# Attention's loops over groups written out, and the opening rotations given to VectorE

### What does this kernel compute?

```python
# layer 0: x (2, 1024, 256), G = H = 4, D = 128
q = einsum("bim,ghmd->bghid", x, w_aq); k = einsum("bim,gmd->bgid", x, w_ak); v = einsum("bim,gmd->bgid", x, w_av)
q, k = _rope(q), _rope(k)            # even*cos - odd*sin, even*sin + odd*cos
s = einsum("bghid,bgjd->bghij", q * m, k * m) - INF * mask
o = einsum("bghij,bgjd->bghid", softmax(s), v)
x = x + ga * einsum("bghid,ghdm->bim", o, w_ao)
# layer 1: H = 16, DN = 128, DR = 64
q_pe, k_rope = apply_rope(q_pe, cos, sin), apply_rope(k_rope, cos, sin)
scores = einsum("bqhd,bkhd->bhqk", concat(q_nope, q_pe), concat(k_nope, k_rope)) * scale + mask
out = einsum("bhqk,bkhd->bqhd", softmax(scores), v)
x = x + ga * out.reshape(bs, seq_len, H * DV) @ wo
```

### What was edited?

All four engines' loops over the groups in attention are written out (8 passes of straight code in each layer in place of 3 iterations of two passes and two more). VectorE rotates all opening heads (`START_DVE` 4 to 5 in layer 0, 2 to 4 in layer 1); the key is among them, so the line that picks its operand changes. GpSimd rotates none of them; it waits until all are done and then makes the two ahead, as before in number.

```diff
-START_DVE = (4, 2)
+START_DVE = (5, 4)
...
# TensorE; ScalarE and GpSimd alike
-                with pe.Fori(0, G - 1) as g:
+                for g in range(G):
                     for b in range(B):
-                        group(g, b, False)
-                for b in range(B):
-                    group(G - 1, b, b == B - 1)
+                        group(g, b, g == G - 1 and b == B - 1)
...
# VectorE
-                    q, r = QT[:, HEADS[L][c], 0:HALF], rope_v[:, c % 2]
+                    q, r = QT[:, HEADS[L][c], 0:HALF] if HEADS[L][c] < HG else K0[0], rope_v[:, c % 2]
...
-                v.wait_ge(s["qk"], mine[0])
                 v.sem_inc(s["qk"], len(mine))
...
-                with v.Fori(0, G - 1) as g:
+                for g in range(G):
                     for b in range(B):
-                        group(g, b)
-                for b in range(B):
-                    group(G - 1, b, last=True)
+                        group(g, b, last=(g == G - 1))
...
# GpSimd
-                for c, m in enumerate(HEADS[L][:np_ - START_DVE[L]]):
-                    roped(0, 0, m, c, 0)
+                pool.wait_ge(s["qk"], np_)
                 for c in range(AHEAD):
                     roped(0, 1, HEADS[L][c], np_ + c)
```

More of the change, by code:

```diff
@@ L769, in attention @@
                     exponent(0, 0, h, h)
-                with act.Fori(0, G - 1) as g:
+                for g in range(G):
                     for b in range(B):
-                        group(g, b, False)
-                for b in range(B):
-                    group(G - 1, b, b == B - 1)
+                        group(g, b, g == G - 1 and b == B - 1)
             act.wait_ge(s_wm, 32)
@@ L1283, in attention @@
                     pool.wait_ge(s["wqs"], 1)
-                for c, m in enumerate(HEADS[L][:np_ - START_DVE[L]]):
-                    roped(0, 0, m, c, 0)
+                pool.wait_ge(s["qk"], np_)
                 for c in range(AHEAD):
                     roped(0, 1, HEADS[L][c], np_ + c)
-                with pool.Fori(0, G - 1) as g:
+                for g in range(G):
                     for b in range(B):
-                        group(g, b, False)
-                for b in range(B):
-                    group(G - 1, b, b == B - 1)
+                        group(g, b, g == G - 1 and b == B - 1)
             copies("A")
```

### What does the profiler show before the change?

How to read it: one execution, slowest core, us unless ns; L and a number is a source line. 1 busy time by engine, 2 the same in 40 slices (tenths; PEclk the granted TensorE clock), 3 DMA queues, 4 the chain that set the end, 5 groups by cost and what they waited for, 6 DMA issues and landing times.

```text
span 2266.9 us, 31433 instructions
## 1 busy us (share of the span) xinstructions
PE 2046.8 (90%) x9802; PEld 1283.2 (57%) x9802; DVE 1107.1 (49%) x2519; ACT 908.1 (40%) x2179; POOL 1017.3 (45%) x855
## 2 busy tenths in 40 slices
PE   8799999999999999997679999999999997988884
PEld 5555555555555556565445555555555556876662
DVE  4633433333343334344665656556656564763335
ACT  2143434344334334345444544444444442223331
POOL 1244444454545363602165443454435502667773
PEclk9899999999999999999689999999999998999997
DMA  6000000000000000000000000000000005029996
GB/s 226 10 1 1 22 0 2 0 22 1 2 1 22 1 1 0 1 28 0 0 1 1 1 1 1 1 2 1 1 1 1 1 15 177 20 69 241 244 243 172
DMA packets 47418, 86.85 MB, mean 38 GB/s; under 512 B 7728, under 2 KB 34352, under 8 KB 46640
## 3 DMA queue, kind: packets, MB, share of 16 engines
q1 hardware_dynamic: 34992, 68.26, 8.8%
q0 software_dynamic: 12288, 16.79, 4.4%
HBM read 67.86 MB, written 17.17 MB: 38 GB/s over the span
## 4 chain that ended last, share of the span: by engine, by line
PE 51%; issue 19%; POOL 17%; DVE 6%; DMA 4%; ACT 2%; SPq 1%; POOLq 0%; DVEq 0%; ACTq 0%
PE sco L465 13%; PE ps L517 10%; PE ps L506 7%; PE ps L450 6%; PE ps L540 5%; POOL big L1247 3%; POOL rtv L1245 3%; POOL rtv L1243 3%; POOL rtv L1241 3%; DMA routed_sum<-big,toku 3%; POOL routed_sum L1351 2%; PE ps L426 2%; PE ps L521 1%; PE ps L529 1%; POOL big L1344 1%
## 5 line engine op out<-in xcount | busy, mean ns | idle before, releaser
L1241 POOL TENSOR_TENSOR rtv<-big,att 128x512 f32<-128x512 f32 (+1 forms) x134 | 170.9, 1275 | 693.6 <-ACT big L746 682.3
L506 PEld LDWEIGHTS ps<-ident,big 128*128 128x128 f32 x2304 | 273.3, 141 | 191.2 <-issue 142.4
L740 ACT ACTIVATE big<-rtv,nmax 128x128 f32<-128x128 f32 (+7 forms) x256 | 198.1, 774 | 383.8 <-DVE nmax L935 383.8
L506 PE MATMUL ps<-ident,big 128*128 128x128 f32 x2304 | 328.0, 275 | 15.4 <-ACT big L740 10.6
L960 DVE COPY PTs<-ps 128x512 f32<-128x512 f32 x216 | 147.7, 684 | 359.8 <-PE ps L506 359.3
L465 PE MATMUL sco<-hT,big 128*128 128x512 f32 (+3 forms) x768 | 297.3, 508 | 17.0 <-issue 16.5
L517 PE MATMUL ps<-PTs,att 128*128 128x512 f32 x576 | 294.8, 593 | 0.0
L740 ACT ACTIVATE big<-Ss,nmax 128x128 f32<-128x128 f32 (+7 forms) x256 | 197.9, 773 | 185.8 <-DVE nmax L935 184.8
L935 DVE CUSTOM_DVE_ANT_0 rtv<-sco,rtv 128x128 f32<-128x128 f32 (+7 forms) x256 | 192.8, 753 | 110.9 <-PE sco L465 109.6
L935 DVE CUSTOM_DVE_ANT_0 Ss<-sco,rtv 128x128 f32<-128x128 f32 (+7 forms) x256 | 191.3, 747 | 64.5 <-PE sco L465 49.8
L465 PEld LDWEIGHTS sco<-hT,big 128*128 128x128 f32 x768 | 130.5, 193 | 136.0 <-issue 113.9
(11 more groups left out here) (200 smaller groups left out, 2942.1 us busy)
## 6 DMA issues: line engine op xcount, KB each, us to landing
att<-in_we SPq DMA_DIRECT2D x64, 496.0 KB, 3.9
routed_sum<-big SPq DMA_DIRECT2D x2, 2176.0 KB, 16.6
vbig<-routed_sum SPq DMA_DIRECT2D x8, 512.0 KB, 8.6
big<-in_wmod SPq DMA_DIRECT2D x2, 1536.0 KB, 8.5
att<-in_we SPq DMA_DIRECT2D x64, 48.0 KB, 4.2
att<-in_wq SPq DMA_DIRECT2D x4, 640.0 KB, 4.0
h_rows<-big SPq DMA_DIRECT2D x17, 128.0 KB, 1.7
X<-in_x SPq DMA_DIRECT2D x1, 2048.0 KB, 12.0
```

The source lines that it names most:

```text
L506: last_ = tr(ptp[c % 2][:, h * P:(h + 1) * P], Pr[:, i % 2, h, j * P:(j + 1) * P], ident[:])
L740: af(Pr[:, i % 2, j, 0:(i + 1) * P], Ss[c % 2][:, 0:(i + 1) * P], ACT.Exp, scale=-1.0, bias=nmax[:, c % 2:c % 2 + 1], accum_out=rsum[:, i ...
L1241: gp.tensor_tensor(r[lo:P, 0, :], q[lo:P], rope[lo:P, 0, w], ALU.mult).then_inc(s["ropem"], 1)
```

### What were the times without the change?

| what | value |
|---|---|
| median time of three executions | 2274.8 us |
| the profiled execution: its own time, its span | 2268.73 us, 2266.9 us |
| busy PE / DVE / ACT / POOL | 90% / 49% / 40% / 45% of the span |
| granted TensorE clock, share of full speed | 0.966 |
| layer 0: projection copies of ScalarE end; VectorE's rotations end; first scores start | 88.03 (first), 96.61 (fifth); 107.90; 108.09 us |
| layer 0: GpSimd's two rotations ahead; its copy of the values; first product with the values | 96.75 to 101.43+1.59 and 108.07 to 112.09+1.28; 113.82+1.04; 118.09 us |
| layer 1: first projection copy ends; VectorE's rotations end; first scores start | 1132.77; 1149.11; 1149.27 us |
| layer 1: GpSimd's last rotation ahead ends; its copy of the values; first product with the values | 1156.95; 1157.29+0.61; 1158.04 us, 0.61 us of wait before it, put down to POOL |
| TensorE busy in layer 1, 1160 to 1345 us | 174.96 of 185 us |

### What happened to the run time?

New time over old: 0.9917, so faster.

The kernel after the change takes 2255.93 us (median of six runs, 2252.74 to 2264.25); the kernel before took 2275.78 us in six (2272.71 to 2282.37). The ratio is 0.9917, with a 95% interval of 0.9893 to 0.9941: 19.9 us less.

The account below looks back on a forecast made before the run. TensorE sets attention's pace (174.96 of 185 us busy in layer 1), so only stops of all engines or late first scores count. Loop turns 15 us plus openings 5 us, 20 off 2274.8, give 2255 us, range 2249 to 2263.

Parts of the forecast that it names:

- A turn of the loop stops everything, four times, 15 us: Attention loops, both layers: turns cost about 2.8 and 3.75 us in layer 0, 4 and 4.7 in layer 1; 15 us.
- The straight passes run no faster than those in the loop: Attention passes: existing straight ones run at the pace of those inside the loop, so writing out otherwise brings and costs nothing.
- the turn stops all engines: Attention loops: only what stops all engines, or delays first scores, is worth time; four turns counted as 15 us.
- VectorE's rotations at 0.69 us once GpSimd is silent, first scores 5.2 us earlier: Layer 0's opening: VectorE operations take 0.69 us alone against 1.64 beside GpSimd; first scores at 102.9 instead of 108.09.
- GpSimd gives part of it back; 3.5 us are left in layer 0 and 1.7 in layer 1: Openings: GpSimd's later rotations and copied values hold the first product, leaving about 3.5 and 1.7 us, together 5.
- The way to the other side: All passes: fetching longer straight code costs 1.5 us in each of 16, 24 us against 20, giving 2279; slower: 0.02.

### Why was the prediction right in sum, with three of its terms off?

The main cause of the 19.9 us is that four turns of a hardware loop (branches from its end back to its start) are gone, at each of which TensorE and VectorE stopped side by side. With the loops written out alone the kernel took 2257.49 us against 2275.75, ratio 0.9924; with the opening rotations moved alone it took 2272.41, ratio 0.9987. The prediction was 2255 us, 15 of 20 us from the loops and 5 from the openings, and 2255.93 was measured.

**A turn of the loop stops everything, four times, 15 us.** Right in sum: the stretches with the turns are 15.2 us shorter in the trace. In layer 0 the two long steps lost 2.89 and 3.82 us, as forecast (2.8 and 3.75). In layer 1, 4.7 was read for the second turn and 4 given to the first; the first lost 2.49 and the second 5.01, so the first was sized too high by 1.5 us. TensorE's first scores behind the four turns of the kernel before show what the sum had no term for (start, duration, the time it stood):

```profile
348.71 1.12 PE L465 MATMUL sco<-big 128*128 128x256 f32 x4 [1.89 <-issue]
585.48 1.86 PE L465 MATMUL sco<-big 128*128 128x256 f32 x4 [1.91 <-issue]
1338.08 1.13 PE L465 MATMUL sco<-hT,big 128*128 128x256 f32 x4 [2.55 <-issue]
1522.14 2.07 PE L465 MATMUL sco<-hT,big 128*128 128x256 f32 x4 [2.83 <-issue]
```

Behind the second turn of each layer the same scores take 1.86 and 2.07 us in place of 1.12 and 1.13: the granted clock was 0.50 there (586 to 589 and 1522.1 to 1525 us) and 1.00 behind the first turns (349 to 352 and 1338 to 1341 us). So the dear turns were those that TensorE left at the lower clock level, and in layer 1 the prediction took one of these as its measure for the other.

**The straight passes run no faster than those in the loop.** This step failed by about 1 us. It came from comparing passes in the loop with the two behind it in one kernel. Written out everywhere, a pass of layer 1 takes 90.52 us, where it took 90.76 in the loop and 90.84 across its exit; in layer 0 it is 116.90 against 116.97. These small terms, 1.0 us together, filled most of what the first turn of layer 1 lacked.

**Where the turn's time lies.** The prediction said that the turn stops all engines. Four runs narrow that to two: TensorE and VectorE. With TensorE's loop alone written out the time stayed (ratio 0.9991), with VectorE's alone too (1.0004), and with both 0.9920, as with all four 0.9924, so what the turns of ScalarE and GpSimd cost does not show. With TensorE's gone, VectorE's branch stands on both sides of 2.92 us in the chain, and TensorE waits 2.62 us for the maximum; with VectorE's gone, TensorE stands 3.30 us itself. That these microseconds are the fetching of the loop's first instructions again is what the transfers suggest, not what a run isolates: in the kernel before, the 5 us around the first turn hold one instruction transfer on one queue and two on the other, in the straight kernel none, and the packets of the whole run fell from 82 and 56 to 72 and 50. The Trainium skill, "Runtime: NRT & Kernel Launch", section Instruction fetch mechanics, says that a taken branch whose target is outside the pages just held forces a fetch of the target page before the engine can go on. The traces agree with it as far as they go: 2.92 and 2.95 us of standstill on VectorE and 1.65 to 3.30 us on TensorE at a turn, and the transfers beside it.

**VectorE's rotations at 0.69 us once GpSimd is silent, first scores 5.2 us earlier.** Right: all 36 operations of the two openings took 0.68 to 0.69 us and the scores came 5.44 us earlier after the first projection in layer 0, 4.80 in layer 1. The Trainium skill, "GPSIMD Engine Reference", section Specifications, names contention of GpSimd with VectorE's operations that have two inputs in SBUF, and these have; the trace agrees with 1.64 us beside GpSimd's rotations.

**GpSimd gives part of it back; 3.5 us are left in layer 0 and 1.7 in layer 1.** GpSimd's rotations and its copy of the values (which the first product waits for) did stand behind the opening, as forecast; the size was too high: 2.30 us are left at the fifth row tile's scores of layer 0's first pass and 1.16 in the second pass of layer 1, 3.5 in place of 5. At the first product with the values the sum still held, 3.35 us earlier in layer 0 and 2.03 in layer 1. The term that was missed comes behind: TensorE had stood for 2.88 and 3.24 us there, its granted clock was 0.54 over the next 3.2 us and 0.50 over the next 3.7, and the first products took 2.08 us in place of 1.02 and 1.12 in place of 0.65. With GpSimd's copy of the values put ahead of its two rotations both stops were gone and the kernel took 2247.99 us, ratio 0.9883 against 0.9917 for the change alone, which shows that the order of GpSimd's work was what took the time.

**The way to the other side: straight code four times as long has to be fetched, and each pass pays 1.5 us for it.** The code is twice as long, not four times: each layer held four written passes (two in the loop, two behind it) and now holds eight. And the cost did not come: every step of layer 0 up to the seventh pass's is 116.89 or 116.90 us in straight code, every one of layer 1 from the second pass's to the seventh's 90.51 to 90.53 us, and fewer instruction packets were moved than with the loop.

So the total was right to 1 us, helped by two errors against each other: the openings gave 1.5 us less, the loops with their passes slightly more than the 15. The closeness is partly luck: the interval of the ratio stands for 13 to 24 us, the named stretches of the two traces hold 18.7, and the loops alone gave 18.3 us by the medians where their stretches hold 15.2.

### What carries over to other kernels?

Look for the turn of a hardware loop by comparing the same step across passes: a step that is longer in every second pass (here by 2.3 to 4.8 us), with "issue" in front of TensorE's next product, is worth the number of turns times that. Write such a loop out on all engines whose turn lies on the path, not only on the one in which the wait is seen: here either of the two alone bought nothing and both bought nearly everything. Where a shared helper is relieved at an opening, order its own list by who waits first (the copy before the rotations ahead), and add to any stop of TensorE what the lower clock costs behind it.

### What did the runs show of the hardware?

- The clock does not fall behind every stop of the same length. In the kernel before, TensorE stood 1.89 us at the first turn of layer 0 and the granted clock stayed 1.00 from 349 to 352 us; at the second it stood 1.91 us, and the clock was 0.50 from 586 to 589, and the second step is 120.72 us where the first is 119.79. The two stretches of the kernel before, in the columns told above:

```profile
349.00:352.00 3.00, 2.51 (x12) 1.75 (x11) 1.16 (x6) 1.26 (x4) 2.30 (x4) 1.00 0.03 8
```

```profile
586.00:589.00 3.00, 3.00 (x11) 2.45 (x10) 0.94 (x5) 1.37 (x4) 2.06 (x4) 0.50 0.03 8
```

- A stop of nearly the same length at the same place can be followed by either level. At the first turn of layer 1 TensorE stood 2.55 us in the kernel before, the clock stayed 1.00 and the step was 93.02 us; with only the openings moved it stood 2.52 us there, the clock was 0.50 from 1337.5 to 1343 us and the step was 95.26. In layer 0 that kernel kept 1.00 behind both turns, with steps of 119.78 and 119.67 us.
- With all loops over the groups in attention in straight code the whole run moved less code (1.58 MB for the page's 28,735 instructions) than with them (1.80 MB for 31,433).
